# GRU scan with an output projection: the last step's rows stored by two DMAs on two queues

### Which function is being tuned?

```python
r = sigmoid(i_r + h_r)                     # gi = x @ W_ih + b_ih, gh = h @ W_hh + b_hh
z = sigmoid(i_z + h_z)
n = tanh(i_n + r * h_n)
h_new = (1.0 - z) * n + z * h              # 32 steps, one after the other
...
scale = mean(abs(weight))
w_t = clip(round(weight / (scale + EPS)), -1, 1)
w_ste = weight + (w_t * scale - weight)
y = einsum('bsi,oi->bso', h_all, w_ste) + bias
return x + y                               # (32, 32, 256) float32
```

### What was edited?

The 32 rows of the last step are no longer stored by one DMA of 32 KB on SP's queue. SP stores columns 0 to 127, which lie in partitions 0 to 63 of last_y, and ScalarE's queue stores columns 128 to 255 from partitions 64 to 127. Both wait for the same addition. The final wait counts one store more. The helper packed moves out of SP's function so that both can use it.

```diff
+        def packed(rows):
+            return rows.rearrange("b (j e) -> j b e", e=BW)
+
         @block.sync
         def _(sp):
-            def packed(rows):
-                return rows.rearrange("b (j e) -> j b e", j=BLOCKS)
-
...
             sp.wait_ge(s_y, LAST + 2)
-            sp.dma_start(packed(y_rows[T * B - B:, :]), last_y[:, :]).then_inc(s_stored, 16)
-            sp.wait_ge(s_stored, 16 * (GROUPS + 1))
+
+            sp.dma_start(packed(y_rows[T * B - B:, 0:D // 2]), last_y[0:P // 2, :]).then_inc(s_stored, 16)
+            sp.wait_ge(s_stored, 16 * (GROUPS + 2))
...
                 step(t, t % RING, t // RING)
+            act.wait_ge(s_y, LAST + 2)
+            act.dma_start(packed(y_rows[T * B - B:, D // 2:]), last_y[P // 2:, :]).then_inc(s_stored, 16)
```

### What did one profiled run look like?

How to read it: one execution, slowest core, us unless ns; L and a number is a source line. 1 busy time by engine, 2 the same in 40 slices (tenths; PEclk the granted TensorE clock), 3 DMA queues, 4 the chain that set the end, 5 groups by cost and what they waited for, 6 DMA issues and landing times.

```text
span 81.6 us, 5188 instructions
## 1 busy us (share of the span) xinstructions
PE 67.6 (83%) x2130; PEld 44.9 (55%) x2130; DVE 61.2 (75%) x319; ACT 38.0 (47%) x172; POOL 0.2 (0%) x4
## 2 busy tenths in 40 slices
PE   4999978978997799679977997799878997797640
PEld 4722656656565466456555664566556655565510
DVE  2043187999997789888898889788988797779760
ACT  0420175555456445644465556555564446444600
POOL 0000000000000000000000000000000000000000
PEclk9999999999999999999999999999999999999999
DMA  0899300400025000500051005000422001100202
GB/s 23 205 384 402 97 8 0 137 0 12 0 77 155 5 8 11 183 8 0 0 160 37 0 0 164 29 0 0 124 74 59 0 13 66 57 0 8 68 2 63
DMA packets 4986, 5.38 MB, mean 66 GB/s; under 512 B 1037, under 2 KB 4205, under 8 KB 4974
## 3 DMA queue, kind: packets, MB, share of 16 engines
q1 hardware_dynamic: 4396, 4.26, 17.2%
q10 hardware_dynamic: 578, 0.96, 3.2%
HBM read 4.17 MB, written 1.05 MB: 64 GB/s over the span
## 4 chain that ended last, share of the span: by engine, by line
PE 45%; DVE 35%; DMA 7%; ACT 5%; issue 3%; ACTq 1%
PE ps_gates L284 23%; DVE n_pre L435 11%; PE ps_in L284 11%; PE ps_y L321 9%; DVE states L449 9%; DMA wi<-w_ih 7%; DVE addends L442 6%; ACT inputs L243 5%; DVE hT L452 4%; PE ps_y L284 2%; DVE inputs L417 2%; DVE wt L482 1%; DVE w_delta L479 1%; DVE w_ternary L474 1%; PE ps_gates L334 1%
## 5 line engine op out<-in xcount | busy, mean ns | idle before, releaser
L284 PE MATMUL ps_gates<-wh,hT 128*32 128x64 f32 x992 | 21.3, 224 | 9.6 <-DVE hT L452 9.2
L284 PEld LDWEIGHTS ps_gates<-wh,hT 128*32 128x32 f32 x992 | 16.1, 109 | 20.5 <-DVE hT L452 17.8
L284 PE MATMUL ps_in<-wi,x_in 128*32 128x192 f32 x496 | 26.7, 332 | 0.1
L435 DVE TENSOR_TENSOR_SCAN n_pre<-ps_gates,inputs 128x64 f32<-128x64 f32 x64 | 15.1, 277 | 9.5 <-ACT inputs L243 8.3
L243 ACT ACTIVATE inputs<-ps_gates 128x64 f32<-128x64 f32 x32 | 7.4, 233 | 24.8 <-PE ps_gates L284 24.8
L284 PEld LDWEIGHTS ps_in<-wi,x_in 128*32 128x32 f32 x496 | 13.7, 111 | 3.4 <-DMA wi<-w_ih 0.8
L449 DVE TENSOR_TENSOR_SCAN states<-factors,addends 128x64 f32<-128x64 f32 x64 | 15.2, 279 | 0.0
L248 ACT ACTIVATE addends<-n_pre 128x32 f32<-128x32 f32 x64 | 13.3, 233 | 0.6 <-DVE n_pre L435 0.4
L236 ACT ACTIVATE ps_gates<-inputs 128x192 f32<-128x192 f32 x32 | 10.8, 337 | 4.2 <-PE ps_gates L334 4.2
L284 PE MATMUL ps_gates<-wh_z,hT 128*32 128x64 f32 x496 | 12.6, 219 | 0.0
L417 DVE TENSOR_TENSOR inputs<-ps_in,gate_bias 128x192 f32<-128x192 f32 x31 | 10.6, 341 | 1.4 <-PE ps_in L284 1.4
(11 more groups left out here) (45 smaller groups left out, 21.0 us busy)
## 6 DMA issues: line engine op xcount, KB each, us to landing
x_in<-xT SPq DMA_DIRECT2D x8, 128.0 KB, 2.5
x_res<-x_rows SPq DMA_DIRECT2D x8, 128.0 KB, 2.3
y_rows<-y SPq DMA_DIRECT2D x7, 128.0 KB
wi<-w_ih SPq DMA_DIRECT2D x1, 384.0 KB, 3.8
wi<-w_ih ACTq DMA_DIRECT2D x1, 384.0 KB, 5.4
wh<-w_hh SPq DMA_DIRECT2D x1, 256.0 KB, 5.2
wh<-w_hh ACTq DMA_DIRECT2D x1, 256.0 KB, 5.4
wh_z<-w_hz ACTq DMA_DIRECT2D x1, 256.0 KB, 5.6
```

Of the source, the lines that this page charges most:

```text
L284: done = pe.matmul(bank[j * B:(j + 1) * B, :], stationary, w[:, j, c0:c1], start=start, stop=stop, tile_position=(0, j * B), skip_group_ch ...
L435: dve.tensor_tensor_scan(n_pre[:, half, :].rearrange("p e k -> p (e k)"), ps_gates[s % 2][:, GATES - 1, c * BW:(c + 1) * BW], inputs[:, s ...
```

### What were the times without the change?

| what | value |
|---|---|
| measured time, median of 3 | 83.01 us (82.57 to 83.78) |
| profiled execution: its own time | 83.53 us |
| profiled execution: span | 81.6 us |
| TensorE / VectorE / ScalarE busy | 67.6 / 61.2 / 38.0 us |
| DMA share of the chain that ended last | 7% |
| DMA packets, bytes | 4986, 5.38 MB |

### What was predicted before the run?

The last store's issue and landing were taken to set the end of the kernel. Gains of 0.13 and 0.1 us less 0.08 made about 0.15 us, or 0.2%, giving 82.87 us, range 82.4 to 83.3.

### Faster or slower?

The edit cost 1.5% of the run time.

The changed kernel took 84.67 us (median of 4 runs, 83.93 to 84.88) against 83.30 us for the kernel before (4 runs, 82.57 to 83.78). The ratio is 1.015, with a 95% interval from 1.0075 to 1.0224: slower by 1.5%, where 0.2% faster was forecast, and outside the stated range. The span of the profiled execution is 82.8 us, where it was 81.6.

A forecast was written before the change was run, and what follows sets the result against it.

The forecast's parts named there:

- Nothing but the last store is left behind the last addition: End of the kernel, after 79.06 us: about 2.2 us of the span, 2.6% of the time, are in reach.
- Half of the blocks are issued in about 0.48 us: Issue of the last store: half the blocks take about 0.48 us on either queue against 0.61, gaining 0.13 us.
- two queues side by side shorten the stretch by 0.1 us: Last store's DMA traffic, 80.3 to 80.9 us, at three tenths of capacity: two queues might shorten it by 0.1 us.
- The 0.6 us before the first packet and the 0.3 us behind the last stay: Around the last store's packets: both waits remain, since each of the two stores pays them.
- ScalarE's waking and its idle queue take back 0.08 us: Last store on ScalarE: waking it and its queue, unused since the start, costs perhaps 0.08 us.
- ScalarE's queue may be slow after 76 idle us: Rival at the last store: issue 0.2 us longer, packets not overlapping, end 0.3 us later; over 2% slower had chance 0.02.
- The range, 82.4 to 83.3 us: Whole kernel: range around the predicted 82.87 us, said to be mostly the spread of the measurement.
- Nothing in the 79 us before changes: Everything up to the last addition, which ends at 79.06 us: claimed unchanged.

### Why was the prediction wrong?

The main cause of the slowdown, as far as the runs show one: each half store runs on two of the 16 DMA engines, where the whole store ran on four (2 and 4 completion packets in the traces), because its destination begins with a dimension of 2 and not of 4. Both halves use the same two engines, so the 128 pieces of 256 bytes take 1.0 us at 37 GB/s in place of 0.5 us at 72. The time from the last addition to the end grew from 2.5 us in both traces of the kernel before to 3.1 and 3.0 us in two traces of the changed one. This is some 0.5 us of the 1.37 us between the medians, 84.67 and 83.30 us.

Two runs leave the number of engines as the cause. With both halves on SP's queue and none on ScalarE's, each half alone moved at 37 GB/s and took about 0.5 us, as long as the whole store did, so the rate is halved without a second queue (3.1 us from the addition to the end). With four stores of one block each, on 16 engines, at the same addresses and on two queues, it was 2.5 us.

Point by point:

- Nothing but the last store is left behind the last addition, and some 2.2 us are in reach. Right. With one store over 16 engines, which writes the columns of the last rows in another order, the end came 0.5 us sooner.
- Half of the blocks are issued in about 0.48 us, a gain of 0.13. Wrong. The halves took 0.61 and 0.64 us, as the whole did at 0.61. What sets the time of an issue is not shown: with 128 pieces over 16 engines on one queue it was 0.42 us, with 64 pieces over 16 engines on each of two queues 0.55 us.
- The packets run at three tenths of the engines' capacity, so two queues side by side shorten the stretch by 0.1 us. This is the step that failed. A share of three tenths was read as 16 engines with room to spare. It was 4 engines that were full, at 18 GB/s each, and then 2, at the same 18 GB/s each whether one queue fed them or two. A busy share that is low and flat from slice to slice is a sign that few engines take part, though not a count of them (0.32 for 4, 0.16 for 2), and a second queue on the same engines has nothing to add. The term was forecast as -0.1 us and measured as some +0.5.
- The 0.6 us before the first packet and the 0.3 us behind the last stay. Right within 0.1 us: the first packets came some 0.6 us behind the issues in the changed kernel too, at about 81.0 us, and the wait ended some 0.4 us behind the last.
- ScalarE's waking and its idle queue take back 0.08 us. About right in size, but not what counted: with the whole store on ScalarE's queue, the issue began 0.04 us behind the addition and took 0.66 us against SP's 0.61.
- ScalarE's queue may be slow after 76 idle us, the strongest way to a slower kernel that was named, at 0.3 us. Not so: the whole store on ScalarE's queue ended in 2.6 us where SP's took 2.5, and the kernel took 83.69 us against 83.51. The time came out slower, but by another mechanism, which was not among the rivals.
- The range, 82.4 to 83.3 us, is mostly the spread of the measurement. Too narrow even for no change, and centred too low: it rested on three runs with a median of 83.01 us, and later medians of the kernel before were 83.30 (4 runs), 83.39 (10), 83.51 (19) and 83.75 us (25).

The 0.5 us do not cover the 1.37 us. Between the two first traces, whose executions differ by 1.35 us, some 0.54 us lie behind the last addition, 0.66 us ahead of it, and the rest outside the span. Of the 0.66 us, 0.58 were lost in the first of the 32 steps, which both kernels run in the same order: its first 32 matmuls took 1.08 us in the changed kernel and 0.69 in the kernel before, and 0.62 in a second trace of each. This can happen without a store on ScalarE's queue: with both halves on SP's queue, where ScalarE stores nothing, they took 1.08 us too. The start of the third step varied by 0.72 us between two traces of the unchanged kernel and by 1.07 us between two of the changed one. One kernel measured against itself gave a ratio of 0.9932 with an interval of 0.9885 to 0.9979. So no cost of the change need be assumed at the start.

A small one is not ruled out. The five traces with a store on ScalarE's queue begin the third step at 13.77 to 14.91 us, the four without at 13.35 to 14.44. The medians leave little room for it: less the kernel before on the same chip, and less the difference behind the last addition, 0.1 us remain for the whole store on ScalarE's queue, 0.2 for two stores over 16 engines, and nothing for four stores or for the changed kernel measured again (83.96 against 83.51 us, from 4 runs, with an interval that holds no change). That the first comparison caught the changed kernel in late starts more often is the likely reading, but it was not shown. "Nothing in the 79 us before changes" holds where it could be seen: from the third step to the last addition it is 64.5 to 64.8 us in all nine traces.

The Trainium skill, "DMA: Bandwidth & Descriptors", has under "Rules for kernel authors" the advice to put a dimension that is a multiple of 16 outermost, as a smaller one of size c confines the DMA to at most c engines. The traces agree for 4 and for 2. Read against the diff, which prints the pattern as "b (j e) -> j b e", it would have given the direction.

### What carries over to other kernels?

Before a small DMA is split, find out how many engines carry it: the packets in excess of the data pieces count them, and the rate in the stretch and its low, flat busy share go with them. If its outermost dimension is small (4 here), a split along that dimension makes each part use fewer engines, and two queues then take turns on them. Stores whose outermost dimension was 32 or 64, on two queues, ended 0.5 to 0.6 us sooner than the split and no sooner than the whole store. Only the single store with 128 outermost ended sooner than that, by 0.5 us, and it puts the columns of the last rows in another order, so it is not a gain that this kernel can take as it is. And a difference of 1% of an 83 us kernel is better judged by the stretch that was changed, in two traces of each, than by four runs, when the start alone varies by 0.7 us.

### What did the runs show of the hardware that was not expected?

- The DMA issue does not follow the bytes. It took 0.61 us for 128 pieces of 256 bytes over 4 engines, 0.61 and 0.64 us for 64 pieces over 2 on each of two queues, 0.61 and then 0.54 us for the same two halves one behind the other on one queue, and 0.42 us for 128 pieces over 16.
- Each 256-byte piece took its engine 14 ns in the stores over four and over two engines, worked out from 72 GB/s on four and from 36 on two. Over 16 engines it was more: 8 pieces on each would be 0.11 us, and the 32 KB of the single store fill more than two slices of 0.125 us, at 174 GB/s in the fullest.
- With 16 engines, one store on one queue ended 2.0 us behind the addition, and two half stores on two queues 2.5: each issue lasted 0.55 us against 0.42, and the two bursts of packets came one behind the other. These are single traces of each, and no run has one half store of that shape alone, so it is likely and not shown that the two queues hinder each other. The Trainium skill, "DMA: Bandwidth & Descriptors", says under "Issuing engines are not separate DMA queues" that issuing on several engines saves the time of the sequencer alone. The changed kernel agrees: its two issues ended 0.67 us behind the addition, and 1.25 us behind it with both on SP's queue, but the end came 3.1 us behind it both times.
- The same 32 matmuls of the first step took 0.62 us in three traces, 0.69 in one, 0.92 in one and 1.08 in four, with a granted clock of 1.00 on record in each, while those of the second step took 0.68 or 0.69 us in all nine. The third step began 0.7 to 1.1 us apart in two executions of one program. What sets the pace of the first step was not found.
